# A two-branch graph network on TensorE: another order of the roundings and roots in the first ten slots

### What is the reference?

```python
def cxin_conv(x, a, eps, W, b):
    ax = a @ x
    h = ax + (1.0 + eps[0]) * ax
    for i in range(3):
        h = relu(h @ W[i].T + b[i])
    return h

h = maximum(layernorm(x), 0)             # over the 128 columns, no weights
out1 = cxin_conv(h,  adj, eps1, W1, b1)
out2 = cxin_conv(x2, adj, eps2, W2, b2)
return x + concatenate((out1, out2), axis=1) @ Wm.T + bm
```

### What does the change do?

The root of chunk 0's variance is taken after the second quarter of tile 0 instead of the third, and the two halves of h of chunk 0 are rounded on VectorE instead of ScalarE. In slots 1 to 9 ScalarE and VectorE handle the tile of `adj` first, and the root, scale, normalization and split of h come after it, h of chunk s-2 in slot s where chunk s-1 was handled. Slot 2's second half is rounded ahead of the normalization of chunk 1. Three of the 13 idle matmuls ahead of the first tile go. Tiles 1 and 2 are stored in memory as contiguous halves. Scales, biases and weights are loaded from ScalarE's queue in slot 7, and used one slot later. SyncE drops one wait, and the last group is within the loop for ScalarE and VectorE.

```diff
--- before.py
+++ after.py
@@ -26,11 +26,11 @@
 STAGE = 4
 LAYERS = 3
 LN_EPS = 1e-5
-WARM = 13
+WARM = 10
 X2, H = 0, 1
 
 
-def gnn_kernel(nc, adj_tiles, adj_first, x, x2, x_t, weights_t, biases, eps, out_t):
+def gnn_kernel(nc, adj_tiles, adj_first, adj_next, x, x2, x_t, weights_t, biases, eps, out_t):
     GROUPS, TILES = adj_tiles.shape[0], adj_tiles.shape[1]
     KBS = TILES * KB_TILE
     TILE_COLS = KB_TILE * ROWS
@@ -132,7 +132,7 @@
         shift_done = sem("shift_done")
         norm_done = sem("norm_done")
         half_norm_done = sem("half_norm_done")
-        half_h_hi_done = sem("half_h_hi_done")
+        first_h_hi_done = sem("first_h_hi_done")
         w_hi_done = sem("w_hi_done")
         w_lo_done = sem("w_lo_done")
         scale_done = sem("scale_done")
@@ -184,7 +184,8 @@
         def load_piece(queue, s, k, n, early):
             g, t = ORDER[s]
             cols = slice(k * ROWS, (k + n) * ROWS)
-            queue.dma_start(adj_raw[:, s % RING, cols], adj_first[k] if s == 0 else adj_tiles[g, t, :, cols]).then_inc(
+            rows = adj_first[k] if s == 0 else adj_next[2 * s - 2 + k // n] if s < 3 else adj_tiles[g, t, :, cols]
+            queue.dma_start(adj_raw[:, s % RING, cols], rows).then_inc(
                 adj_landed[s % RING] if early is None else early_landed[early], 16)
 
         block = ctx.enter_context(nc.Block())
@@ -199,7 +200,6 @@
 
             def load_x2(c):
                 if c >= STAGE:
-                    sp.wait_ge(x2_hi_done, c - STAGE + 1)
                     sp.wait_ge(x2_lo_done, c - STAGE + 1)
                 sp.dma_start(x2_raw[:, c % STAGE, :], x2[c]).then_inc(x2_landed[c % STAGE], 16)
 
@@ -220,10 +220,6 @@
                     load_x(c)
                 if s < TILES:
                     load_x2(s)
-                if s == TILES:
-                    sp.dma_start(eps_sb[:, :], eps.to_broadcast([P, 2])).then_inc(small_landed, 16)
-                    sp.dma_start(bias[:, :], biases).then_inc(small_landed, 16)
-                    sp.dma_start(w_raw[:, :], weights_t).then_inc(w_landed, 16)
             with sp.Fori(2, GROUPS) as g:
                 for t in range(TILES):
                     load_tile(g, t)
@@ -274,12 +270,6 @@
                                           scale=rstd[:, n % 2, col], bias=shift[:, n % 2, col])
                 last.then_inc(norm_done if KB_TILE - 1 in nodes else half_norm_done, 1)
 
-            def split_first_h(half):
-                act.wait_ge(*((half_norm_done, 1) if half == 0 else (norm_done, 1)))
-                cols = slice(half * CHUNK // 2, (half + 1) * CHUNK // 2)
-                act.activation(feat_hi[:, H, cols], h_full[:, 0, cols], ACT.Copy).then_inc(
-                    half_h_hi_done if half == 0 else h_hi_done, 1)
-
             def split_h(c):
                 act.wait_ge(norm_done, c + 1)
                 act.activation(chunk(feat_hi, H, c), h_full[:, c % 2, :], ACT.Copy).then_inc(h_hi_done, 1)
@@ -301,6 +291,11 @@
             def rows(g):
                 return bass.ds(g * ROWS, ROWS)
 
+            def load_constants():
+                act.dma_start(eps_sb[:, :], eps.to_broadcast([P, 2])).then_inc(small_landed, 16)
+                act.dma_start(bias[:, :], biases).then_inc(small_landed, 16)
+                act.dma_start(w_raw[:, :], weights_t).then_inc(w_landed, 16)
+
             def load_residual(g):
                 act.dma_start(x_res[:, :], x_t[:, rows(g)]).then_inc(res_in_y_out, 16)
 
@@ -315,31 +310,31 @@
             split_x2(0)
             split_piece(0, *pieces(0)[0])
             split_piece(0, *pieces(0)[1])
+            root_of_variance(0)
             split_piece(0, *pieces(0)[2])
-            root_of_variance(0)
             split_piece(0, *pieces(0)[3])
             normalize(0, range(KB_TILE // 2))
-            split_first_h(0)
             normalize(0, range(KB_TILE // 2, KB_TILE))
-            split_first_h(1)
             split_piece(1, *pieces(1)[0])
             split_piece(1, *pieces(1)[1])
             split_x2(1)
+            split_piece(2, *pieces(2)[0])
             root_of_variance(1)
-            split_piece(2, *pieces(2)[0])
+            split_piece(2, *pieces(2)[1])
             normalize(1)
             split_h(1)
-            split_piece(2, *pieces(2)[1])
-            root_of_variance(2)
             for s in range(3, 2 * TILES):
                 split_piece(s, *pieces(s)[0])
+                if s in (3, 5, 7):
+                    root_of_variance((s + 1) // 2)
                 if s <= TILES:
                     split_x2(s - 1)
-                    normalize(s - 1)
-                    split_h(s - 1)
-                if s in (4, 6):
-                    root_of_variance(s // 2 + 1)
-                if s == TILES + 1:
+                if 4 <= s <= TILES + 1:
+                    normalize(s - 2)
+                    split_h(s - 2)
+                if s == TILES - 1:
+                    load_constants()
+                if s == TILES + 2:
                     act.wait_ge(w_landed, 16)
                     act.activation(w_hi[:, :], w_raw[:, :], ACT.Copy).then_inc(w_hi_done, 1)
                     load_residual(0)
@@ -378,9 +373,8 @@
                 store(g - 1)
                 load_residual(g)
 
-            with act.Fori(3, GROUPS - 1) as g:
+            with act.Fori(3, GROUPS) as g:
                 group(g)
-            group(GROUPS - 1)
 
             act.wait_ge(acc_x2_done, GROUPS)
             act.activation(act_full[:, X2, :], acc[X2][:, :], ACT.Copy,
@@ -477,8 +471,13 @@
                 dve.scalar_tensor_tensor(out=shift[:, n % 2, cols], in0=mean_var[:, cols, 0], scalar=-1.0,
                                          in1=rstd[:, n % 2, cols], op0=ALU.mult, op1=ALU.mult).then_inc(shift_done, 1)
 
+            def split_first_h(half):
+                dve.wait_ge(*((half_norm_done, 1) if half == 0 else (norm_done, 1)))
+                cols = slice(half * CHUNK // 2, (half + 1) * CHUNK // 2)
+                dve.tensor_copy(feat_hi[:, H, cols], h_full[:, 0, cols]).then_inc(first_h_hi_done, 1)
+
             def split_h(c):
-                dve.wait_ge(h_hi_done, c + 1)
+                dve.wait_ge(*((first_h_hi_done, 2) if c == 0 else (h_hi_done, c)))
                 dve.tensor_tensor(chunk(feat_lo, H, c), h_full[:, c % 2, :], chunk(feat_hi, H, c),
                                   ALU.subtract).then_inc(h_lo_done, 1)
 
@@ -491,7 +490,9 @@
             deviations(0)
             split_piece(0, *pieces(0)[1])
             split_piece(0, *pieces(0)[2])
+            split_first_h(0)
             split_piece(0, *pieces(0)[3])
+            split_first_h(1)
             split_h(0)
             split_piece(1, *pieces(1)[0])
             split_piece(1, *pieces(1)[1])
@@ -500,21 +501,22 @@
             split_x2(1)
             deviations(1)
             split_piece(2, *pieces(2)[0])
+            split_piece(2, *pieces(2)[1])
             split_h(1)
-            split_piece(2, *pieces(2)[1])
             statistics(2)
             moments(2)
             for s in range(3, 2 * TILES):
+                split_piece(s, *pieces(s)[0])
                 if s in (3, 5, 7):
                     deviations((s + 1) // 2)
-                split_piece(s, *pieces(s)[0])
                 if s <= TILES:
                     split_x2(s - 1)
-                    if s in (3, 5):
-                        statistics((s + 3) // 2)
-                        moments((s + 3) // 2)
-                    split_h(s - 1)
-                if s == TILES + 1:
+                if 4 <= s <= TILES + 1:
+                    split_h(s - 2)
+                if s in (4, 6):
+                    statistics(s // 2 + 1)
+                    moments(s // 2 + 1)
+                if s == TILES + 2:
                     dve.wait_ge(small_landed, 32)
                     for n, b in enumerate((H, X2)):
                         dve.tensor_scalar(agg_scale[:, b:b + 1], eps_sb[:, n:n + 1], 1.0, 1.0, ALU.add,
@@ -546,9 +548,8 @@
                     if t == 3 + LAYERS:
                         residual(g - 1)
 
-            with dve.Fori(3, GROUPS - 1) as g:
+            with dve.Fori(3, GROUPS) as g:
                 group(g)
-            group(GROUPS - 1)
 
             for i in range(LAYERS):
                 dve.wait_ge(tail_x2_full_done, i + 1)
@@ -605,7 +606,7 @@
                 if t == TILES - 1:
                     mm.then_inc(acc_x2_done, 1)
                 if g == 0:
-                    pe.wait_ge(h_hi_done, t + 1)
+                    pe.wait_ge(h_hi_done, t)
                     pe.wait_ge(h_lo_done, t + 1)
                 add_blocks(H, t, 0, KB_TILE, False, banks, slot)
                 add_blocks(H, t, 0, KB_TILE, True, banks, slot).then_inc(tile_used, 1)
@@ -638,14 +639,14 @@
                 add(X2, feat_lo, adj_hi, (3,))
                 pe.wait_ge(early_lo_done, 2)
                 add(X2, feat_hi, adj_lo, (1,))
-                pe.wait_ge(half_h_hi_done, 1)
```

(5 more changed lines are left out.)

### Where does the old version spend its time?

One profiled execution on the slowest core, in us unless ns is written; L12 is line 12 of the kernel. 1 busy time (PEld: TensorE's weight loads), 2 busy tenths in 40 slices (PEclk: granted clock), 3 DMA queues, 4 the chain that ended last, 5 costly groups with the idle time before them and its releaser, 6 DMA issues.

```text
span 409.8 us, 4672 instructions
## 1 busy us (share of the span) xinstructions
PE 402.8 (98%) x1748; PEld 326.3 (80%) x1748; DVE 241.0 (59%) x316; ACT 185.3 (45%) x189; POOL 0.2 (0%) x4
## 2 busy tenths in 40 slices
PE   8989999999999999999999999999999999999996
PEld 3767888888888888888888888888888888888884
DVE  5789983766747607665267544666266561847423
ACT  6769983364436233551524416334163541536112
POOL 0000000000000000000000000000000000000000
PEclk9999999999999999999999999999999999999999
DMA  7998875642644635428273481735725455440100
GB/s 273 415 351 301 297 287 206 222 190 102 211 173 182 242 116 218 186 109 274 85 282 127 143 297 51 277 109 213 241 102 205 164 201 198 125 186 0 51 2 26
DMA packets 15133, 76.20 MB, mean 186 GB/s; under 512 B 1936, under 2 KB 2192, under 8 KB 7312
## 3 DMA queue, kind: packets, MB, share of 16 engines
q1 hardware_dynamic: 12672, 71.71, 47.6%
q10 hardware_dynamic: 2448, 4.33, 3.1%
HBM read 73.93 MB, written 2.10 MB: 186 GB/s over the span
## 4 chain that ended last, share of the span: by engine, by line
PE 92%; DVE 3%; ACT 2%; DMA 1%; SPq 0%; issue 0%; DVEq 0%
PE acc_h L585 37%; PE acc_x L585 36%; PE layer_ps L585 8%; PE layer_ps L675 8%; PE merge_ps L675 2%; DVE adj_lo L436 1%; DMA adj_raw<-adj_first 1%; ACT adj_hi L251 1%; ACT act_full L273 1%; DVE stats L449 1%; PE layer_ps L731 1%; DVE y_sb L571 0%; SPq L187 0%; DVE mean_var L456 0%; ACT feat_hi L280 0%
## 5 line engine op out<-in xcount | busy, mean ns | idle before, releaser
L409 DVE TENSOR_TENSOR adj_lo<-adj_raw,adj_hi 128x2048 fp32r<-128x2048 f32 x48 | 109.4, 2289 | 60.9 <-ACT adj_hi L241 60.9
L241 ACT ACTIVATE adj_hi<-adj_raw 128x2048 fp32r<-128x2048 f32 x48 | 90.4, 1908 | 27.2 <-issue 24.7
L585 PE MATMUL acc_x<-adj_hi,feat_hi 128*128 128x512 f32 x224 | 87.6, 391 | 0.9 <-ACT adj_hi L251 0.9
L585 PE MATMUL acc_x<-adj_hi,feat_lo 128*128 128x512 f32 x224 | 87.3, 390 | 0.0
L585 PE MATMUL acc_h<-adj_hi,feat_hi 128*128 128x512 f32 x224 | 87.2, 389 | 0.0
L585 PE MATMUL acc_h<-adj_hi,feat_lo 128*128 128x512 f32 x224 | 87.2, 389 | 0.0
L298 ACT ACTIVATE act_full<-layer_ps,bias 128x512 f32<-128x512 f32 x42 | 28.9, 689 | 101.6 <-PE layer_ps L675 101.4
L585 PE MATMUL acc_x<-adj_lo,feat_hi 128*128 128x512 f32 x224 | 60.2, 390 | 0.2 <-DVE adj_lo L436 0.2
L585 PE MATMUL acc_h<-adj_lo,feat_hi 128*128 128x512 f32 x224 | 60.1, 390 | 0.0
L416 DVE CAST act_hi<-act_full 128x512 fp32r<-128x512 f32 x56 | 23.7, 423 | 54.9 <-ACT act_full L298 54.9
L585 PEld LDWEIGHTS acc_x<-adj_hi,feat_hi 128*128 128x128 f32 x224 | 42.0, 188 | 10.5 <-ACT adj_hi L251 1.3
(11 more groups left out here) (75 smaller groups left out, 253.2 us busy)
## 6 DMA issues: line engine op xcount, KB each, us to landing
adj_raw<-adj_tiles SPq DMA_DIRECT2D x61, 1024.0 KB, 4.8
x_raw<-x SPq DMA_DIRECT2D x15, 256.0 KB, 7.3
adj_raw<-adj_tiles SPq DMA_DIRECT2D x4, 512.0 KB, 7.5
x_res<-x_t ACTq DMA_DIRECT2D x8, 256.0 KB, 3.2
y_t<-y_sb ACTq DMA_DIRECT2D x7, 256.0 KB, 2.7
adj_raw<-adj_first SPq DMA_DIRECT2D x4, 256.0 KB, 4.3
w_raw<-weights_t SPq DMA_DIRECT2D x1, 512.0 KB, 6.9
x_raw<-x ACTq DMA_DIRECT2D x1, 256.0 KB, 3.4
```

Source lines behind the costliest of these rows:

```text
L241: act.activation(adj_hi[:, t % RING, :], adj_raw[:, t % RING, :], ACT.Copy).then_inc(adj_hi_done, 1)
L409: dve.tensor_tensor(adj_lo[:, t % RING, :], adj_raw[:, t % RING, :], adj_hi[:, t % RING, :], ALU.subtract).then_inc(adj_lo_done, 1)
L585: mm = pe.matmul(banks[b][:, :], feat[:, b, kb * P:(kb + 1) * P], rows, start=(kb == 0 and not lo_tile and feat is feat_hi), stop=(kb == K ...
```

### How long did it take before?

| what | us |
|---|---|
| median of 3 runs (lowest to highest) | 410.56 (410.47 to 411.69) |
| profiled execution: its time / its span | 411.55 / 409.8 |
| PE (TensorE) busy in the span | 402.8 (98%) |
| DVE (VectorE) busy | 241.0 (59%) |
| ACT (ScalarE) busy | 185.3 (45%) |
| PE busy from 400 to 410 us | 5.82 |

### What was expected?

Outside the edges TensorE was taken to bound the kernel, with waits in the first 40 us. Gains of 0.5 + 2.25 + 0.91 = 3.7 us at most, taken as 3.4, gave 407.1 us, range 406.2 to 408.7.

### Did it help?

The edit saved 1.0% of the run time.

The changed kernel takes 406.96 us (406.66 to 407.35, 5 runs) against 411.38 us (410.47 to 411.69) of the kernel before in the same comparison: a ratio of 0.9898, 95% interval 0.9884 to 0.9911, so 4.4 us less by the medians. The profiled execution took 407.35 us, its span is 405.6 us against 409.8.

The account below looks back on a forecast made before the run.

Parts of the forecast that it names:

- Slots 2 to 4: TensorE's waits behind late tile roundings: 2.25 us lost up to slot 3, another 0.91 in slots 3 and 4, nearly all removed.
- The whole order has to move: Follow-up's theory for one root moved behind tile 3: slot 4 waits about 1.5 us, time falls by about 0.5 us.
- VectorE was tight but in time: About 5.4 us of VectorE work per slot; slot 4's low part ready at about 28.1, h at 29.5 us.
- Slot 0: Earlier root and first half of h rounded on VectorE by 9.35 us: slot 0 ends about 0.5 us earlier.
- The rolled group lies off the path; I give it nothing: Last group within the loops of ScalarE and VectorE: off the path, given no gain.
- The other parts that were given nothing: Contiguous tiles and the constants' new queue: off the path, given no gain.
- The rival (TensorE's clock halves after fewer idle matmuls): Start: TensorE stands still before 6.4 us, clock halves for one slot, costing 5.4 us, about 412.5 us; chance of slower 0.04.

Follow-up runs that it names:

- the rest: Kernel before with only contiguous tiles 1 and 2, constants from ScalarE's queue in slot 7, one SyncE wait less and the last group within the loops: 410.51 us, ratio 0.9979.

### Why was the prediction right, and where it was wrong?

The forecast was 407.1 us, measured were 406.96 us. The main cause is the one it named: the time that TensorE lost in slots 2 to 4 (a slot is one tile of `adj`, 24 matmuls), because ScalarE rounded a tile only behind work that waits for VectorE's statistics (tile 3 from 24.11 us on, after the change from 18.66). With the new order of slots 1 to 9 alone the kernel took 408.69 instead of 411.77 us, 3.1 us less, and slot 5 started 2.98 us earlier. In the full change slot 5 and the last products start 3.19 us earlier, and another 1.0 us was won behind the last matmul, where the prediction had put nothing.

- **Slots 2 to 4: right in mechanism, one distance misread.** The prediction took the lost time from the distances between the first matmuls of slots, against 24 x 0.227 = 5.44 us, and not from the busy share. It put 2.25 us up to slot 3 and 0.91 us in slots 3 and 4. The first is too large by 0.23 us, as it took 18.37 us for the start of slot 2, which the trace has at 18.60 us. So 2.02 + 0.91 = 2.93 us were lost, and with the new order of slots 1 to 9 alone exactly these 2.93 us went away between slots 1 and 5. After the change the slots follow at 5.44 us. The Trainium skill, page "Perfetto Trace Analysis", section "Identifying the Most-Contended Engine", says that the busy share of matmuls is not a good measure of how close TensorE is to roofline, since they are pipelined; this trace agrees: the share was 98% before and 99% after, while 3.19 us of TensorE's path went away.
- **The whole order has to move: right that one step is not enough.** With only one root and its deviations (the scale and shift) put behind tile 3, slot 3 started 0.82 us earlier, ScalarE then waited 2.41 us for the shift ahead of tile 4, and 0.25 us were left at slot 5. In the full change h comes one slot later, so that tile 4 is rounded from 22.15 us on, ahead of the shift, which VectorE computes only at 24.46 us. Which of the remaining steps of the new order are needed was not tried one by one.
- **VectorE was tight but in time: right.** Slot 4's low part was forecast for 28.1 us; it ran from 25.14 to 27.4 us. The h of chunk 2 was split by 28.6 us, forecast 29.5.
- **Slot 0: the mechanism holds, the size is open.** The root ahead of the third quarter and h rounded on VectorE were to give 0.5 us. With slot 0's part alone slot 1 starts 0.60 us earlier; in the profile of the full change 0.26 us, where the second quarter of the tile was rounded from 6.40 instead of 5.79 us. In six profiles with slot 0 as before, slot 1 starts anywhere from 12.83 to 13.35 us, so neither figure is firm. Alone the part made the kernel 1.2 us faster, because it also shortens the waits that the other order removes: it moves slot 5 by 1.18 us and the other order moves it by 2.98 us, 4.16 together, but both at once move it by 3.19. So parts measured alone don't add up: slot 0, slots 1 to 9 and the rest gave 1.20 + 3.08 + 1.26 = 5.5 us against 411.77 us, the whole 4.4 us against 411.38.
- **"The rolled group lies off the path; I give it nothing": wrong by 1.0 us.** With the last group within the loops of ScalarE and VectorE, and nothing else, the kernel took 410.69 instead of 411.71 us, and ScalarE's last store landed after 1.8 instead of 2.8 us. The other parts that were given nothing hold as far as was tried: the constants on the other queue alone gave a ratio of 1.0 (0.999 to 1.001), and constants, contiguous tiles, one wait less and loops together a ratio of 0.9979, the same as the loops alone. The contiguous tiles were not tried by themselves.
- **The base was low, and that the time is right to 0.1 us is luck.** The forecast took 3.4 us from 410.56 us, the median of three runs. In the comparison with the changed kernel the one before took 411.38 us, and over 29 runs 411.77 us: 24 of them lie above 411.3 and 5 below 410.8. The base was 0.8 us too low and the end's 1.0 us was missing; the two cancel. The gain was forecast as 3.4 us and measured as 4.4. That 3.4 is close to what TensorE gained (3.19 us) is in part luck too, as the distance was misread and a slot 0 of 0.5 us was counted.
- **The rival (TensorE's clock halves after fewer idle matmuls) did not happen.** The granted clock is 1.00 in every stretch of the first 60 us, although TensorE waited 0.72 us for the second quarter.

### What carries over to other kernels?

Put work that the bottleneck engine needs soon ahead of work that itself waits for another engine, and give a chain that goes back and forth between two engines a whole stage of slack; here, moving one link alone shifted the wait by a stage. Measure what an engine lost by the distances between its starts, stage by stage, against the distance when it flows, and check that each start is the first of its stage. Code that runs off the critical path can still change the end: whether the last stage of the two helper engines was rolled or unrolled was worth 1 us here. Take the base from as many runs as the kernel's own spread asks for. And compare several parts alone before adding them up, since two of them may remove the same wait.

### What did the runs show of the hardware?

- The last store's landing has two values, about 1.8 us and 2.7 to 3.0 us, though nearly all of its data has moved within 1.6 us of the issue at the same rate. The kernels with the last group unrolled show the later one in all five profiles, those with rolled loops the earlier one (1.8 us) in all three. In three of the five nothing moves after 1.6 us, in the two others a trickle of packets goes on until 2.4 and 2.8 us. Why is open: which of the two engines' loops it is was not tried apart, and what passes between the last packet and the landing is not in the trace.
- The Trainium skill, page "Runtime: NRT & Kernel Launch", section "Instruction fetch mechanics", says that each engine's sequencer fetches its instructions through a DMA queue of its own, that crossing a block is mostly hidden, and that a taken branch whose target lies outside the loaded blocks stalls, so that kernels prefer unrolling where possible. The measurement here goes the other way: the rolled form was 1.0 us faster, with 5 instead of 6 packets in one instruction queue of the profile (q14), in all three rolled and all five unrolled profiles. That these fetches are the cause was not shown.
- TensorE can lose time that the list of waits doesn't hold: 2.93 us in slots 2 to 4 by the starts (18.60 to 37.85 us, less three slots of 5.44 us), 1.4 us by the list.
